# Exponent differences of the scans on four quarters of the TensorE array

**Profiler page.** The page is one execution under the profiler, slowest core; times in us unless marked ns, Lnnn a source line. Parts: engine busy times, 40 slices in busy tenths (PEclk is TensorE's granted clock), DMA queues, the critical chain, the costliest instruction groups (busy, mean ns, idle before and its releaser), DMA issues. The chain is left out here.

```text
span 1067.3 us, 31531 instructions; the slowest of 8 cores (1057.0 to 1067.3 us)
## 1 busy us (share of the span) xinstructions
PE 897.4 (84%) x12794; PEld 761.9 (71%) x12794; DVE 640.7 (60%) x1073; ACT 515.7 (48%) x1072; POOL 504.1 (47%) x543
## 2 busy tenths in 40 slices
PE   2199999497997896899985189999999999999297
PEld 1177777497997794588775178888888888887176
DVE  1622222001213672688898468888888888898495
ACT  2134444253343331577986345555555555554375
POOL 2310000000000503566451379999999989899350
PEclk9999999698897896999998589999999999999599
DMA  9356687768841200134365745456665766662782
GB/s 181 80 176 180 196 188 191 226 161 212 220 135 24 87 1 9 69 95 148 121 186 145 189 108 139 130 159 181 190 183 154 188 185 182 175 186 81 203 217 60
DMA packets 150678, 158.59 MB, mean 149 GB/s; under 512 B 72037, under 2 KB 144437, under 8 KB 148598
## 3 DMA queue, kind: packets, MB, share of 16 engines
q1 hardware_dynamic: 144998, 140.96, 49.2%
q10 hardware_dynamic: 5536, 15.61, 5.4%
HBM read 96.91 MB, written 65.25 MB: 152 GB/s over the span
## 5 line engine op out<-in xcount | busy, mean ns | idle before, releaser
L1726 ACT ACTIVATE sc_e<-sc_ps_diff 128x336 f32<-128x336 f32 x224 | 89.2, 448 | 163.3 <-PE sc_ps_diff L1605 163.0
L1643 PE MATMUL sc_ps_yd<-sc_xdt,sc_m 64*56 64x32 f32 x5376 | 161.7, 214 | 3.9 <-issue 2.3
L1643 PEld LDWEIGHTS sc_ps_yd<-sc_xdt,sc_m 64*56 64x56 f32 x5376 | 148.6, 128 | 18.6 <-issue 5.1
L105 POOL TENSOR_TENSOR mo_gl<-space,mo_gh 96x1344 fp32r<-96x1344 f32 x1 | 4.4, 4417 | 231.6 <-ACT mo_gh L698 231.6
L1515 POOL TENSOR_TENSOR sc_xdd<-sc_xdt,sc_ecum 128x384 f32<-128x384 f32 x112 | 100.3, 896 | 22.9 <-ACT sc_ecum L1718 8.2
L655 DVE TENSOR_TENSOR space<-tp_ps_tp,space 96x448 f32<-96x448 f32 x42 | 23.5, 613 | 138.6 <-PE tp_ps_tp L610 137.8
L1506 POOL TENSOR_TENSOR sc_xdt<-sc_u 128x384 f32<-128x384 f32 x112 | 94.4, 843 | 23.6 <-PE sc_ps_yd L1643 21.7
L645 ACT COPY tp_o<-tp_ps_op 56x896 f32<-56x896 f32 x36 | 59.4, 1650 | 89.8 <-PE tp_ps_op L600 89.8
L1795 DVE TENSOR_TENSOR sc_m<-sc_e,sc_ps_misc 128x672 f32<-128x672 f32 x112 | 94.3, 842 | 9.9 <-PE sc_ps_misc L1612 9.9
L1524 POOL TENSOR_TENSOR sc_kept<-sc_state,sc_ecum 128x384 f32<-128x384 f32 x112 | 93.8, 838 | 0.0
L916 POOL TENSOR_TENSOR si_u<-si_u,si_part 128x448 f32<-128x448 f32 x56 | 66.4, 1186 | 47.3 <-ACT si_part L1001 41.9
(11 more groups left out here) (224 smaller groups left out, 2336.8 us busy)
## 6 DMA issues: line engine op xcount, KB each, us to landing
sc_u<-u SPq DMA_DIRECT2D x112, 178.5 KB
y<-sc_y SPq DMA_DIRECT2D x56, 168.0 KB
first<-sc_y SPq DMA_DIRECT2D x52, 168.0 KB
sc_first<-first SPq DMA_DIRECT2D x52, 168.0 KB
so_y<-y SPq DMA_DIRECT2D x22, 336.0 KB, 9.3
toeplitz<-tables SPq DMA_DIRECT2D x56, 126.0 KB
gated_w<-pr_xo SPq DMA_DIRECT2D x56, 126.0 KB
gated_h<-pr_xo SPq DMA_DIRECT2D x56, 126.0 KB
```

The costliest lines, as they stand in the source:

```text
L1643: ins = pe.matmul(yd_ps[half * HALF:half * HALF + SIDE, cols], m_[P][rows, h], xdt[P][rows, cols], start=True, stop=True)
L1726: act.activation(e[n % NE][:, hs].rearrange("p h q -> p (h q)"), diff_ps[:, half, 0:HALF_E], ACT.Exp).then_inc(e_ready, 1)
```

**Old kernel.**

- time, median of 3 runs: 1074.77 us (1072.73 to 1080.44)
- time of the profiled execution: 1069.15 us
- its span, slowest core (core 3): 1067.3 us (1057.0 to 1067.3 over the cores)
- TensorE busy: 897.4 us (84%)
- VectorE busy: 640.7 us (60%)
- ScalarE busy: 515.7 us (48%)
- GpSimd busy: 504.1 us (47%)
- mean granted TensorE clock, median of each die: 0.928, 0.927

**Task.**

```
dA   = dt * A                            # per token and head
Acum = cumsum(dA)                        # along the chunk
diff = Acum[q] - Acum[s]                 # every pair of tokens, every head
Lmat = where(tri, exp(diff), 0)          # tri: the other way round for the backward direction
Y_diag = einsum(C, B, Lmat, x * dt)      # within the chunk
states = einsum(B, exp(Acum[-1] - Acum), x * dt)
Y_off  = einsum(C, prev_state, exp(Acum))
```

**Patch.** The lower six heads of each direction (half 0) are still contracted on the rows of their own direction. The upper six heads (half 1) are contracted on the rows of the other direction: their pieces are copied across by DMA (`crossed`, and two of the four spreads), `unseen` gets a second mask for them, and the four products of a kind go to four different quarters of the array. Both halves are computed before the one increment of `differed`; the wait for `e_ready` stands once, ahead of both. The copy of the rates is made in two operations, since the rows of `cut` are now ordered by half, piece and head. A group has 6 DMAs instead of 2. The counts of products and of exponentials are the same.

```diff
 differences(n), TensorE
-                pe.wait_ge(spread_in[g % 2], (g // 2 + 1) * 2 * 16)
-                for half in range(2):
-                    after(pe, e_ready, 2 * n + half - 1)
-                    hs = slice(half * HALF_HEADS, (half + 1) * HALF_HEADS)
-                    for d in range(2):
-                        not_seen = unseen[part(d)].unsqueeze(1).to_broadcast([HALF, HALF_HEADS, SIDE])
-                        pe.matmul(diff_ps[d * HALF:d * HALF + SIDE, half, 0:HALF_E], own[part(d)], not_seen, start=True, stop=False)
-                    for d in range(2):
-                        rows = slice(d * HALF, d * HALF + ROWS)
-                        ins = pe.matmul(diff_ps[d * HALF:d * HALF + SIDE, half, 0:HALF_E], cut[g % 2][rows, x], spread[g % 2][rows, hs, x], start=False, stop=True)
-                    ins.then_inc(differed, 1)
+            ACROSS = ((0, 0), (0, 1), (1, 0), (1, 1))
+                pe.wait_ge(spread_in[g % 2], (g // 2 + 1) * SPREADS * 16)     # SPREADS = 6
+                after(pe, e_ready, 2 * n)
+                for half, d in ACROSS:
+                    at = d ^ half
+                    not_seen = unseen[part(at), half].unsqueeze(1).to_broadcast([HALF, HALF_HEADS, SIDE])
+                    pe.matmul(diff_ps[d * HALF:d * HALF + SIDE, half, 0:HALF_E], own[part(at)], not_seen, start=True, stop=False)
+                for half, d in ACROSS:
+                    at = (d ^ half) * HALF
+                    rows, hs = slice(at, at + ROWS), slice(half * HALF_HEADS, (half + 1) * HALF_HEADS)
+                    ins = pe.matmul(diff_ps[d * HALF:d * HALF + SIDE, half, 0:HALF_E], (cut, crossed)[half][g % 2][rows, x], spread[g % 2][rows, hs, x], start=False, stop=True)
+                ins.then_inc(differed, 1)
 copy_rates(g), ScalarE
-                act.copy(copies[g % 2][:, :, 0:CUT_ROWS]..., rates[g % 2]...).then_inc(copied, 1)
+                for half in range(2):
+                    rows, hs = slice(half * HALF_CUT, (half + 1) * HALF_CUT), slice(half * HALF_HEADS, (half + 1) * HALF_HEADS)
+                    mine = rates[g % 2][:].rearrange("p t j h -> p (t j) h")[:, :, hs].unsqueeze(2).to_broadcast([128, GROUP, PIECES, HALF_HEADS])
+                    act.copy(copies[g % 2][:, :, rows].rearrange("p x (r h) -> p x r h", r=PIECES), mine).then_inc(copied, 1)
 spread_pieces(g), issued by ScalarE in unit 3 of the group before
-                for d in range(2):
-                    to = slice(d * HALF + CUT_ROWS, d * HALF + ROWS)
-                    act.dma_start(spread[g % 2][to], cut[g % 2][d * HALF:d * HALF + CUT_ROWS]).then_inc(spread_in[g % 2], 16)
+                for half in range(2):
+                    for d in range(2):
+                        at = (d ^ half) * HALF
+                        hs = slice(half * HALF_HEADS, (half + 1) * HALF_HEADS)
+                        mine = slice(d * HALF + half * HALF_CUT, d * HALF + (half + 1) * HALF_CUT)
+                        act.dma_start(spread[g % 2][at + CUT_ROWS:at + ROWS, hs], cut[g % 2][mine]).then_inc(spread_in[g % 2], 16)
+            def cross_pieces(g):            # issued by ScalarE in unit 4 of the group before
+                for d in range(2):
+                    here, over = d * HALF, (1 - d) * HALF
+                    act.dma_start(crossed[g % 2][over:over + ROWS], cut[g % 2][here:here + ROWS]).then_inc(spread_in[g % 2], 16)
 exponentials(n), ScalarE
+                act.wait_ge(differed, n + 1)
+                done(act, m_ready, n - NE)
                 for half in range(2):
-                    act.wait_ge(differed, 2 * n + half + 1)
-                    done(act, m_ready, n - NE)
                     hs = slice(half * HALF_HEADS, (half + 1) * HALF_HEADS)
                     act.activation(e[n % NE][:, hs]..., diff_ps[:, half, 0:HALF_E], ACT.Exp).then_inc(e_ready, 1)
```

More of the change, by code:

```diff
@@ L1202, in __init__ @@
     def __init__(self, S):
-        self.all = S.sb("scan_masks", [128, SUMS * 128 + 2 * SIDE + 2 * HEADS + 2])
+        self.all = S.sb("scan_masks", [128, SUMS * 128 + 3 * SIDE + 2 * HEADS + 2])
         self.loaded = S.sem("scan_masks_in")
         at = SUMS * 128
-        self.own, self.unseen = (self.all[:, at + k * SIDE:at + (k + 1) * SIDE] for k in range(2))
-        at += 2 * SIDE
+        self.own, self.unseen = self.all[:, at:at + SIDE], self.all[:, at + SIDE:at + 3 * SIDE]
+        at += 3 * SIDE
         self.pattern, self.one_row = (self.all[:, at + k * HEADS:at + (k + 1) * HEADS] for k in range(2))
@@ L1272, in scans @@
         ROWS = CUT_ROWS + PIECES
+        HALF_CUT = CUT_ROWS // 2
+        SPREADS = 6
         spread = S.sb2("spread", [128, HEADS, GROUP, SIDE], dtype=BF16)
@@ L1275, in scans @@
         first_piece, second_piece, beyond_first = S.sb("first_piece", [128, GQ], BF16), S.sb("second_piece", [128, GQ], BF16), S.sb("beyond_first", [128, GQ])
-        own, unseen = (S.sb(n, [128, SIDE], BF16) for n in ("own", "unseen"))
+        own, unseen = S.sb("own", [128, SIDE], BF16), S.sb("unseen", [128, 2, SIDE], BF16)
+        crossed = S.sb2("crossed", [128, GROUP, SIDE], dtype=BF16)
         NE, E_AHEAD = 3, 2
@@ L1427, in load_rates @@
                 after(sp, summed, g - 1)
-                after(sp, copied, g - 1)
+                after(sp, copied, 2 * (g - 1))
                 c = g * CHUNKS
@@ L1578, in sums_along @@
             def sums_along(g):
-                pe.wait_ge(copied, g + 1)
+                pe.wait_ge(copied, 2 * (g + 1))
                 if g < 2:
@@ L1682, in copy_rates @@
                 act.wait_ge(rates_in[g % 2], (g // 2 + 1) * PAIRS * 2 * 16)
-                act.copy(copies[g % 2][:, :, 0:CUT_ROWS].rearrange("p x (r h) -> p x r h", r=PIECES), rates[g % 2][:].rearrange("p t j h -> p (t j) h").unsqueeze(2).to_broadcast([128, GROUP, PIECES, HEADS])).then_inc(copied, 1)
+                for half in range(2):
+                    rows, hs = slice(half * HALF_CUT, (half + 1) * HALF_CUT), slice(half * HALF_HEADS, (half + 1) * HALF_HEADS)
+                    mine = rates[g % 2][:].rearrange("p t j h -> p (t j) h")[:, :, hs].unsqueeze(2).to_broadcast([128, GROUP, PIECES, HALF_HEADS])
+                    act.copy(copies[g % 2][:, :, rows].rearrange("p x (r h) -> p x r h", r=PIECES), mine).then_inc(copied, 1)
             def cut_first(g):
@@ L1699, in spread_pieces @@
                 act.wait_ge(patterned, 2)
-                after(act, differed, (g - 1) * GROUP * 2)
+                after(act, differed, (g - 1) * GROUP)
+                for half in range(2):
[5 more added lines that the diff above has]
+            def cross_pieces(g):
                 for d in range(2):
-                    to = slice(d * HALF + CUT_ROWS, d * HALF + ROWS)
-                    act.dma_start(spread[g % 2][to], cut[g % 2][d * HALF:d * HALF + CUT_ROWS]).then_inc(spread_in[g % 2], 16)
+                    here, over = d * HALF, (1 - d) * HALF
+                    act.dma_start(crossed[g % 2][over:over + ROWS], cut[g % 2][here:here + ROWS]).then_inc(spread_in[g % 2], 16)
             def take_turned(n):
@@ L1736, in _ @@
             spread_pieces(0)
+            cross_pieces(0)
             take_turned(1)
@@ L1756, in _ @@
                         spread_pieces(g + 1)
+                    if n % GROUP == 4:
+                        cross_pieces(g + 1)
                 if g + 2 < NG and n % GROUP == 5:
@@ L1784, in cut_pieces @@
                 dve.wait_ge(second_cut, g + 1)
-                after(dve, differed, (g - 1) * GROUP * 2)
-                after(dve, spread_in[g % 2], g // 2 * 2 * 16)
+                after(dve, differed, (g - 1) * GROUP)
+                after(dve, spread_in[g % 2], g // 2 * SPREADS * 16)
                 dve.scalar_tensor_tensor(out=cut[g % 2][:].rearrange("p x q -> p (x q)"), in0=second_piece[:], scalar=masks.less_second, in1=beyond_first[:], op0=ALU.mult, op1=ALU.add).then_inc(cut_ready, 1)
@@ L1834, in _ @@
             dve.tensor_copy(own[:], masks.own).then_inc(masked, 1)
-            dve.tensor_copy(unseen[:], masks.unseen).then_inc(masked, 1)
+            dve.tensor_copy(unseen[:].rearrange("p c q -> p (c q)"), masks.unseen).then_inc(masked, 1)
             beyond(0)
@@ L2142, in lay_out_weights @@
     own = pos[:, None] == q[None]
-    unseen = token & np.where(back[:, None], pos[:, None] < q[None], pos[:, None] > q[None])
+    unseen = np.concatenate([token & np.where(b[:, None], pos[:, None] < q[None], pos[:, None] > q[None]) for b in (back, ~back)], 1)
     forward, backward = (np.repeat(d[:, None], 128, 1) & token for d in (~back, back))
@@ L2148, in lay_out_weights @@
     sums = np.stack([upto, forward, backward, later], 1).astype(np.float32).reshape(128, -1)
-    piece, head = pos // HEADS, pos % HEADS
+    near = HEADS // 2
+    of = pos // (PIECES * near)
+    piece, head = np.where(of < 2, pos // near % PIECES, PIECES), of * near + pos % near
     pattern = -((piece < PIECES)[:, None] & (head[:, None] == np.arange(HEADS)[None])).astype(np.float32)
```

**Effect.** The edit cost 0.91% of the run time.

The changed kernel takes 1083.28 us (median of 16 runs) against 1074.07 us for the kernel before (16 runs): 1.0091 times as long, 95% interval 1.0071 to 1.0112. That is slower by about 9.8 us, where 17 us less were forecast. Some executions of every kernel here show a lower granted clock on a whole die: the medians contain them, the ratios leave them out. The profiled execution took 1083.76 us, its slowest core (core 3) 1082.0 us.

A forecast was written before the change was run, and what follows sets the result against it. TensorE was taken to set the pace, GpSimd close behind. Of at most 32 us saved, GpSimd lets 19 us through; less 2 us for a longer start and late copies, 17 us gained: 1058 us, range 1045 to 1077.

The forecast's parts named there:

- The four quarters overlap in bf16, two rounds in place of four, 0.29 us less a unit.: TensorE's exponent differences: two rounds of about 0.15 us replace four, at most 32 us over 112 units.
- The crossed copy has nearly two units, 6 us, to land: ScalarE's DMA copy for the next group: claimed nearly two units, 6 us, to land.
- 2 us in the sum for a longer start and an occasional late copy: Deduction from the 19 us gain for a longer start and occasional late copies, leaving 17 us gained.
- "has room": ScalarE's queue: claimed able to issue four more small DMAs per group of eight units.
- Each unit runs a fixed round of 3.30 us on TensorE: In the scans: TensorE, 98% busy, sets the pace; GpSimd's steady operations and an addition fill about 2.98 us.
- 112 x 0.17 is 19 us: GpSimd's wait for TensorE's products, 0.17 us a unit, bounds the gain at 19 us; then GpSimd paces the loop.
- The exponentials should start as early as now.: Exponentials after the differences: no later start, since the last of four products lands where the first half did.
- The strongest way to the other side: Quarters do not overlap in bf16 and crossed copies land about 1 us late at 13 group starts: 1088 us.
- "Within 1%": Outcome for the whole kernel: time within 1% of the kernel before, chance 0.28.
- slower by over 1%: Outcome for the whole kernel: over 1% slower than the kernel before, chance 0.10.

The follow-up runs named there:

- GpSimd made lighter: Kernel before, skip term (from third unit) and first-half addition for 32 of 384 channels: 1068.70 us (0.9934); with products on four quarters too, 1067.23 us (0.9913).

**Why the prediction was wrong.**

The kernel became 0.9% slower (interval 0.7 to 1.1%), where 1.6% less was forecast. The main cause is the two crossed copies of each group, which land after TensorE wants them and bring the lower clock with the wait: with these copies left out after the first groups, and all else of the change kept, the kernel took 0.9976 of the time of before in place of 1.0091. That is 12 us. About half of it is the lateness by itself: with all copies issued one unit earlier the waits at the group starts were gone and the kernel took 1.0030; what the copies cost beyond that was not taken apart. The second half of the miss is that the gain on the other side was 4.4 us and not 19: the kernel before with its products on four quarters and no added DMA took 0.9959.

- **The four quarters overlap in bf16, two rounds in place of four, 0.29 us less a unit.** Right in kind and somewhat too large. Four pairs of products start within 0.32 us of one another, beside four others, and with GpSimd made lighter a unit without a gap falls from 2.98 to 2.75 us, by 0.23 us.
- **"The crossed copy has nearly two units, 6 us, to land", and 2 us in the sum for a longer start and an occasional late copy.** This is the step that failed first. On core 3 at one group start the issue of the second crossed copy ends 2.5 us before TensorE could start the group (701.69 against about 704.2) and the work starts at 707.36, 5.7 us after the issue. I counted two whole units from the unit's number. The copy's turn comes behind the exponentials, behind the four spreads, and behind the issue of the first crossed copy, each issue taking about 0.8 us. Over the eight cores 63 of 104 group starts were late, and these gaps sum to 8.5 us a core in the scans, before their effect on the clock.
- **ScalarE "has room" for four more small DMAs.** Wrong as a way of counting: 50% busy says nothing of a queue that is held 3.1 us in one unit of about 3.3. Of itself this was cheap, however: with four spreads and no crossed copy the kernel took 0.9976, against 0.9959 with the quarters and the two DMAs of before.
- **Each unit runs a fixed round of 3.30 us on TensorE, and GpSimd fills 2.98 us of it.** The 3.30 us is a mean. In the kernel before, five units of a group of eight take 2.98 to 3.07 us in the median and the third to fifth 3.80, 3.30 and 3.92. So GpSimd's mean work of 2.98 us already filled the short units.
- **"112 x 0.17 is 19 us", what GpSimd lets through.** Mis-sized: it measured 4.4 us. I took GpSimd's waits as the only thing that could hold the gain back. With the quarters alone GpSimd did hold much of it: the sixth unit of a group came down only to 2.94 us, and TensorE's gaps between products of different kinds grew from 3.0 to 11.7 us a core, 6.4 of them behind GpSimd's `xdd` and behind VectorE's `y`, which itself waits for GpSimd's addition. With GpSimd lighter in both kernels these 6.4 us fell to 0.1, and still the quarters gave only 0.2%. What took it there was TensorE's own supply of instructions (gaps inside runs of like products: 2.1 us a core in the kernel before, 9.4 with the quarters, 13.1 with the quarters and a lighter GpSimd) and the clock at these gaps (6.5, 14.0 and 21.8 us at the lower level).
- **"The exponentials should start as early as now."** Not quite: the last of the four pairs starts 0.32 us behind the first, where the last pair of the first half started 0.14 us behind it. The cost was small: TensorE's gaps that end with an exponential went from none to 1.0 us a core.
- **The clock was left out of the sum.** It was 1.00 in the stretch of the scans that the prediction shows, and I kept it there. In the changed kernel 25.3 us a core run at the lower of the two levels, 18.8 us more than before. At half speed that is 9.4 us of TensorE's work (half of 18.8), more than the 7.3 us by which the scans grew on the mean of the cores. Over the eight cores of the changed kernel a straight line through stretch against half-clock time has a slope of 0.51 us per us. All 24 falls of the clock that began in its scans have a gap of TensorE of 1.08 us or more close by, from 1.1 us before its end to 2.0 us behind it, the largest of them a late copy in 13 and a gap in a run in 10.
- **The strongest way to the other side** had the crossed copy late by 1 us at 13 group starts, 13 us in all, which was the mechanism. But it bound this to quarters that do not overlap, and they do. "Within 1%", where the result lies, had a chance of 0.28, and slower by over 1% one of 0.10.

The Trainium skill (TensorE: Matmul & The Clock Gate, HAM oscillation — how this bites in real kernels) tells of a loop that waits for DMA and starts again with a cold array, the penalty being half of the throttled time. The slope of 0.51 agrees with the half. The waits in its example are about 3 to 5 us long; here gaps of 1.08 to 3.00 us stood beside the falls, and the measurement decides. The same skill (Runtime: NRT & Kernel Launch, Instruction fetch mechanics) says that instructions come in 16 KiB blocks and that crossing a block's boundary is "mostly hidden". The size agrees (1.67 MB in 102 packets); the second half holds for the kernel before, with 2.1 us a core, and no longer for the faster ones.

Not settled: how the small gain divides exactly. The table's means of the cores give an estimate, in which half of the added half-clock time counts as lost and overlaps are not taken off. With the quarters alone, gaps in a run took 7.3 us more, gaps between different products 8.7 and the clock 3.8, and the scans shortened by 1.1 us in that profile: the quarters' own saving was then about 21 us. With the lighter GpSimd it was about 27 us (3.0 measured, 11.5, 4.0 and 8.4 lost). The changed kernel comes to about 23 us (5.7, 7.0 and 9.4 lost, 8.5 more at the group starts, less the 7.3 by which it was longer). All three are within 5 us of the 26 us that 0.23 us in each of 111 units would give. No run of its own shows these sums. Nor was a fetch of instructions taken away; only more instructions were tried. So with GpSimd as it is, its hold and the supply of instructions took about equal parts, and which of them would be worth removing first stays open.

**What to carry to other kernels.**

When a change adds a transfer in front of a fixed step, count from the end of its issue in the timeline, with every earlier issue on that queue, to the instant at which the fastest engine will want it in the changed kernel; a share of busy time does not show this room. When TensorE has been kept 98% busy by runs of small products, a gap of a microsecond can cost twice, once itself and once in the clock: 24 of the 56 gaps over 1 us in the changed kernel's scans had a fall of the clock beside them. And a small-product loop can run into its supply of instructions as soon as its products get faster: look for idle time inside a run of like products, with no releaser, before promising that freed array time is paid out. Look also at the spread of the rounds and not at their mean alone: another engine whose mean work just fits the mean round may already fill the short ones.

**What the runs showed of the hardware.**

- Four 64x56 quarter products in bf16, 336 columns each and four different streams, overlap as the fp32 ones of 192 columns do: eight starts in 0.32 us, where those have eight in 0.36 us.
- A DMA issue by ScalarE holds its queue for 0.75 us (spreads) to 0.85 us (crossed copies) in the median of core 3 and does not show as busy; the activation behind it is then put down to another releaser.
- TensorE's instructions arrive in blocks of 16 KB, one in about 250 of its records, and it can run out of them. All 585 gaps over 0.25 us inside runs of like products ended 1.15 to 1.75 us after a block's transfer; they lasted up to 2.7 us. With 12 more sequencer instructions a unit the sum went from 2.1 to 4.9 us a core.
- Beside single gaps of 1.08 to 3.00 us in an otherwise full TensorE, the changed kernel's clock fell 24 times to its lower level, for 3.4 to 10.2 us each; more than half of the gaps over 1 us had no such fall.
